# Soft-MoE dispatch and memory projection: plain fp32 products against three split fp32r products, with a reordered loop

## What was changed

In dispatch the normed slots and the turned input are each held as two fp32r parts, a high one and a remainder, and the logits are the sum of three products of parts (high by high, high by remainder, remainder by high). ScalarE makes the high part of each input tile and GpSimd the remainder, one tile ahead. On TensorE the logits of tile n now stand ahead of the transposes of tile n-1.

In the memory projection the weights of q, k, v and u are scaled by the norm's weight where it applies and split once; only the layer-normed tile is turned, and split; q, k and v come from it by three products each, and the norm's factor `sc` is applied as they leave PSUM. u is made turned, split, and compared with the turned input (128 columns) and with the segment sums, which VectorE takes from the turned tile in PSUM; the running mean is applied as a weighted row sum of that product. The elu is put together by VectorE (negative part), ScalarE (positive part and exp) and GpSimd (the sum).

```diff
...
-        sn_t = ph.sb("sn_t", [P, 2, E * P])
...
+        xw = ph.sb("xw", [P, 2, 2, 2, P], F32R)
...
 
-            for b in range(B):
-                gp.wait_ge(*mb_copied(b + 1))
+            def keep_lo(t):
+                b, n = t // N, t % N
+                gp.wait_ge(*x_hi(t + 1))
+                gp.tensor_tensor(xw[:, t % 2, 1], xt[b % 2][:, n], xw[:, t % 2, 0], ALU.subtract).then_inc(x_lo.sem, 1)
+
+            def below_max(b, n):
+                if n == 0:
+                    gp.wait_ge(*mb_copied(b + 1))
+                gp.wait_ge(*l_copied(b * N + n + 1))
+                gp.tensor_tensor(lg[b % 3][:, n], lg[b % 3][:, n], mb[:, :], ALU.subtract).then_inc(ld_done.sem, 1)
+
+            keep_lo(0)
+            for s in range(B + 1):
+                c = widest_in(s)
                 for n in range(N):
-                    gp.wait_ge(*l_copied(b * N + n + 1))
-                    gp.tensor_tensor(lg[b % 3][:, n], lg[b % 3][:, n], mb[:, :], ALU.subtract).then_inc(ld_done.sem, 1)
+                    if s * N + n + 1 < B * N:
+                        keep_lo(s * N + n + 1)
+                    if c is not None:
+                        below_max(c, n)
 
         @block.tensor
         def _(pe):
...
-                if e:
-                    pe.wait_ge(prep_a, e + 1)
+                if e > 1:
+                    pe.wait_ge(prep_l, e - 1)
                 for c in range(2):
-                    mm = pe.transpose(tp[:, c], emb[:, e, c * P:c * P + P], ident[:, :])
+                    mm = pe.transpose(tp[:, 4 * (e % 2) + c], emb[:, e, c * P:c * P + P], ident[:, :])
                 mm.then_inc(prep_p, 1)
-            pe.wait_ge(prep_a, E + 1)
+            pe.wait_ge(prep_l, E)
...
                 else:
                     pe.wait_ge(*l_copied(s * N + n - 1))
+                pe.wait_ge(*x_lo(s * N + n + 1))
                 for c2 in range(2):
...
+                    for m, (p, q) in enumerate(((0, 0), (0, 1), (1, 0))):
+                        for c in range(2):
+                            mm = pe.matmul(into[:, 4 * c2:4 * c2 + 4], xw[:, n % 2, p, c],
+                                           sn_t[:, q, c, c2 * 512:c2 * 512 + 512], start=m == 0 and c == 0,
+                                           stop=m == 2 and c == 1)
                 mm.then_inc(l_done.sem, 1)
 
             def turn_run(b):
@@ -986,12 +1006,12 @@
                 b, c, d = logits_in(s), widest_in(s), slots_of(s)
                 for n in range(N):
                     turned = (c, N - 1) if n == 0 else (b, n - 1)
+                    if b is not None:
+                        logits(b, n)
                     if turned[0] is not None:
                         if s >= 3:
                             pe.wait_ge(*slt_copied((s - 3) * E + (n or N) - 1 + (N if n else 0)))
                         turn_ec(*turned)
-                    if b is not None:
-                        logits(b, n)
                     if n == 0:
                         if c is not None:
...
@@ -1011,7 +1031,7 @@
             ac.activation(ss[:, :], ss[:, :], ACT.Sqrt).then_inc(prep_a, 1)
             for e in range(E):
                 ac.wait_ge(prep_p, e + 1)
-                ac.activation(sn_t[:, :, e * P:e * P + P], tp[:, 0:2], ACT.Copy).then_inc(prep_a, 1)
+                ac.activation(sn_t[:, 0, :, e * P:e * P + P], tp[:, 4 * (e % 2):4 * (e % 2) + 2], ACT.Copy).then_inc(prep_a, 1)
...
 
+            def keep_hi(t):
+                b, n = t // N, t % N
+                if n == 0:
+                    ac.wait_ge(*xt_in[b % 2](b // 2 + 1))
+                ac.wait_ge(*l_done(t - 1))
+                ac.activation(xw[:, t % 2, 0], xt[b % 2][:, n], ACT.Copy).then_inc(x_hi.sem, 1)
+
             def exp_row(b, n):
                 ac.wait_ge(*nmc_ready(b * N + n + 1))
                 ac.wait_ge(*ec_turned(b * N + n - 1))
...
 
+            keep_hi(0)
             for s in range(STEPS_D + 1):
                 b, c, d = logits_in(s), widest_in(s), slots_of(s)
                 for n in range(N):
                     if b is not None:
+                        if s * N + n + 1 < B * N:
+                            keep_hi(s * N + n + 1)
                         logit_tile(b, n)
                     if n and d is not None:
...
                 ve.tensor_tensor(emb[:, e], emb[:, e], gam[:, :], ALU.mult).then_inc(prep_v, 1)
+            for e in range(E):
+                ve.wait_ge(prep_a, e + 2)
+                ve.tensor_tensor(sn_t[:, 1, :, e * P:e * P + P], tp[:, 4 * (e % 2):4 * (e % 2) + 2],
+                                 sn_t[:, 0, :, e * P:e * P + P], ALU.subtract).then_inc(prep_l, 1)
...
@@ -1499,18 +1531,19 @@
         gsum = ph.sb("gsum", [P, 1])
         grec = ph.sb("grec", [P, 1])
         gate = ph.sb("gate", [P, 4, W1])
...
+                gp.wait_ge(*xn_done(t - 1))
+                gp.tensor_tensor(rs[:, u], v2[:, u], power[:, :], ALU.pow).then_inc(rs_done.sem, 1)
+                gp.wait_ge(*rs_done(t + 1))
+                gp.wait_ge(*pos_done(t - 3))
+                gp.tensor_tensor(sc[:, i % 4:i % 4 + 1], rs[:, u, 1:2], rs[:, u, 2:3], ALU.mult).then_inc(sc_made.sem, 1)
+
+            def add(t, k, i):
                 u = i % 2
...
+                gp.wait_ge(*eq_done(t + 1))
+                gp.wait_ge(*pos_done(t + 1))
+                gp.wait_ge(*stored[i % 4](quarter(k, i)))
+                gp.tensor_tensor(pqk[:, i % 4], pos[:, u], eq[:, u], ALU.add).then_inc(pqk_done.sem, 1)
+
+            staggered(gp, ALL, [(1, roots), (4, add)], R)
 
         @block.vector
         def _(ve):
-            ve.wait_ge(preset, 3)
-            ve.wait_ge(const_in, 8 * 16)
+            ve.wait_ge(preset, 4)
+            ve.wait_ge(const_in, 6 * 16)
+            for c in range(2):
+                ve.tensor_scalar(w_f[:, c, 0:3 * D], w_f[:, c, 0:3 * D], nw[:, c:c + 1], None, ALU.mult).then_inc(w_scaled, 1)
+            for c in range(2):
+                ve.wait_ge(w_hi, c + 1)
+                ve.tensor_tensor(w_s[:, 1, c], w_f[:, c], w_s[:, 0, c], ALU.subtract).then_inc(w_lo, 1)
 
             def stats(t, k, i):
                 u = i % 2
@@ -1621,46 +1665,55 @@
                 ve.bn_aggr(mv[:, u], stat[:, :]).then_inc(mv_done.sem, 1)
                 ve.wait_ge(*mv_done(t + 1))
                 ve.wait_ge(*rs_done(t - 1))
-
                 ve.tensor_scalar(v2[:, u, 0:1], mv[:, u, 1:2], LN_EPS, None, ALU.add)
+                ve.tensor_scalar(v2[:, u, 2:3], mv[:, u, 1:2], LN_EPS, None, ALU.add)
                 ve.tensor_scalar(v2[:, u, 1:2], mv[:, u, 1:2], 1 + RMS_EPS, RMS_EPS * LN_EPS, ALU.mult, ALU.add) \
                     .then_inc(v2_done.sem, 1)
 
             def norms(t, k, i):
                 u = i % 2
-                ve.wait_ge(*rs_done(t + 1))
+                ve.wait_ge(*sc_made(t + 1))
                 ve.wait_ge(*xn_stored[i % 4](quarter(k, i)))
-                ve.wait_ge(*projected(t - 3))
+                ve.wait_ge(*turned(t - 3))
                 ve.tensor_scalar(xn[:, i % 4], xt[:, i % 4], mv[:, u, 0:1], rs[:, u, 0:1], ALU.subtract, ALU.mult) \
                     .then_inc(xn_done.sem, 1)
...
+
+            def keep_lo(t, k, i):
+                ve.wait_ge(*x_hi(t + 1))
+                ve.tensor_tensor(xT[:, i % 4, 1], p_t[:, :, :], xT[:, i % 4, 0], ALU.subtract).then_inc(x_lo.sem, 1)
+                ve.wait_ge(*m_lo(t - 1))
+                ve.tensor_reduce(ms[:, i % 2], p_t[:, :, :].rearrange("p c (s t) -> p c s t", t=SEG), AX.X, ALU.add) \
+                    .then_inc(m_summed.sem, 1)
+
+            def below_zero(t, k, i):
                 u = i % 2
-
                 ve.wait_ge(*projected(t + 1))
...
+                ve.wait_ge(*eq_done(t - 1))
+                ve.tensor_scalar(neg[:, u], p_qk[u][:, :], sc[:, i % 4:i % 4 + 1], 0.0, ALU.mult, ALU.min) \
+                    .then_inc(neg_done.sem, 1)
+
+            def keep_u(t, k, i):
+                u = i % 2
+                ve.wait_ge(*u_hi(t + 1))
+                ve.tensor_tensor(uT[:, u, 1], p_u[:, :, :], uT[:, u, 0], ALU.subtract).then_inc(u_lo.sem, 1)
+
+            def keep_m(t, k, i):
+                ve.wait_ge(*m_hi(t + 1))
+                ve.tensor_tensor(mT[:, parity(k), 1, :, 2 * i:2 * i + 2].rearrange("p a c s -> p (a c) s"), ms[:, i % 2],
+                                 mT[:, parity(k), 0, :, 2 * i:2 * i + 2].rearrange("p a c s -> p (a c) s"), ALU.subtract) \
+                    .then_inc(m_lo.sem, 1)
+
+            def gates(t, k, i):
+                n = 2 * i + 1
+                g = gs[:, i % 4]
+                ve.wait_ge(*compared(t + 1))
                 ve.wait_ge(*gate_done(t - 3))
...
+                ve.tensor_tensor_reduce(junk[:, :], p_c[:, 0:P], ravg[:, :], 1.0, 0.0, ALU.mult, ALU.add, g[:, n:n + 1]) \
+                    .then_inc(cur_done.sem, 1)
                 if i:
-                    ve.tensor_copy(g[:, 0:n - 1], p_sc[:, 0:n - 1])
```

(170 more changed lines are left out.)

79 lines of the change are left out of this document (12 added, 67 removed).

## The program it belongs to

```python
# layer 0, dispatch (x here is the layer-normed input)
xn = rmsnorm(x, norm_gamma)
sn = rmsnorm(slot_embeds, slot_norm_gamma)
logits = jnp.einsum('bnd,esd->bnes', xn, sn)              # 1024 slots per token
dispatch = jax.nn.softmax(logits, axis=1)
combine = jax.nn.softmax(logits.reshape(b, n, e * s), axis=-1)
slots = jnp.einsum('bnd,bnes->besd', xn, dispatch)
...
# layer 1, memory attention (x here is the layer-normed input)
xn = x * jax.lax.rsqrt(jnp.mean(x * x, axis=-1, keepdims=True) + EPS) * norm_w
q, k, v = (proj(Wq), proj(Wk), proj(Wv))                  # xn @ W.T
pq = jax.nn.elu(q) + 1.0
pk = jax.nn.elu(k) + 1.0
...
m_stack = xc.mean(axis=2)                                 # mean of each segment of 64 tokens
m_current = (jnp.cumsum(xc, axis=2) / counts).reshape(B, T, D)
u = x @ Wu.T
sc_cached = jnp.einsum('btd,bnd->btn', u, m_stack) * scale
sc_cur = jnp.sum(u * m_current, axis=-1, keepdims=True) * scale
attn_w = jax.nn.softmax(jnp.concatenate([sc_cached, sc_cur], axis=-1), axis=-1)
```

## The kernel as it stood

| what | before |
|---|---|
| median of 3 runs | 4383.23 us (4376.25 to 4396.19) |
| the profiled execution | 4378.12 us, span 4376.5 us |
| granted TensorE clock over the span | 0.951 |
| PE busy | 3868.7 us (88%) |
| DVE busy | 2814.0 us (64%) |
| ACT busy | 1888.5 us (43%) |
| POOL busy | 1384.8 us (32%) |

### Profiler output for the unedited kernel

One profiled execution on the slowest core, in us unless ns is written; L12 is line 12 of the kernel. 1 busy time (PEld: TensorE's weight loads), 2 busy tenths in 40 slices (PEclk: granted clock), 3 DMA queues, 4 the chain that ended last, 5 costly groups with the idle time before them and its releaser, 6 DMA issues. The chain is left out here.

```text
span 4376.5 us, 85520 instructions
## 1 busy us (share of the span) xinstructions
PE 3868.7 (88%) x26448; PEld 2736.9 (63%) x26448; DVE 2814.0 (64%) x5176; ACT 1888.5 (43%) x3625; POOL 1384.8 (32%) x1724
## 2 busy tenths in 40 slices
PE   8959999999956999979989989999787875999998
PEld 5534444444423666669988877887566664677776
DVE  7968877777624555424434445665567675788887
ACT  4527777777733444336441113444232322333333
POOL 5532222222201332300000002221454543677776
PEclk9969999999978999989999999999899998999999
DMA  6874555544221232222227753444433332111111
GB/s 216 281 184 82 90 90 88 87 80 84 55 80 72 98 116 99 81 86 105 87 95 242 239 184 123 143 143 135 130 101 95 104 99 59 39 56 54 53 53 51
DMA packets 399195, 476.79 MB, mean 109 GB/s; under 512 B 91793, under 2 KB 302353, under 8 KB 397906
## 3 DMA queue, kind: packets, MB, share of 16 engines
q1 hardware_dynamic: 396754, 464.82, 37.9%
q0 software_dynamic: 2176, 8.39, 0.6%
HBM read 269.60 MB, written 201.88 MB: 108 GB/s over the span
## 5 line engine op out<-in xcount | busy, mean ns | idle before, releaser
L706 ACT ACTIVATE at_pt<-at_st 128x512 f32<-128x512 f32 x1152 | 625.4, 596 | 219.0 <-PE at_st L621 204.6
L743 DVE TENSOR_REDUCE at_parts<-at_sm 128x8 f32<-128x1024 f32 x320 | 390.4, 1220 | 154.8 <-PE at_sm L604 100.9
L573 POOL TENSOR_SCALAR_AFFINE_SELECT at_pt<-at_pt 128x256 f32<-128x256 f32 x512 | 198.9, 406 | 720.6 <-ACT at_pt L706 720.6
L621 PEld LDWEIGHTS at_st<-at_qs,at_ks 64*128 64x128 f32 x1536 | 134.9, 191 | 380.4 <-ACT at_pt L706 335.2
L621 PE MATMUL at_st<-at_qs,at_ks 64*128 64x512 f32 (+3 forms) x1536 | 294.8, 421 | 77.5 <-ACT at_pt L706 52.8
L741 DVE TENSOR_REDUCE at_parts<-at_sm 128x2 f32<-128x1024 f32 x256 | 312.6, 1221 | 32.2 <-PE at_sm L597 28.5
L638 PE MATMUL at_o<-at_pt,at_vs 128*32 128x512 f32 (+3 forms) x3072 | 327.8, 515 | 0.7 <-ACT at_nmt L695 0.4
L597 PE MATMUL at_sm<-at_ks,at_qs 48*128 48x128 f32 (+3 forms) x2304 | 275.3, 327 | 42.8 <-DMA at_ks<-s_qk_parts 28.2
L910 POOL TENSOR_TENSOR di_lg<-di_lg,di_mb 128x1024 f32<-128x1024 f32 x64 | 162.3, 2575 | 455.2 <-ACT di_mb L1032 455.2
L2135 DVE SCALAR_TENSOR_TENSOR rt_acc<-rt_p_r,rt_gt,rt_acc 128x256 f32<-128x256 f32 x512 | 247.1, 483 | 83.1 <-PE rt_p_r L2006 69.2
L597 PEld LDWEIGHTS at_sm<-at_ks,at_qs 48*128 48x128 f32 x2304 | 199.8, 202 | 89.0 <-DVE at_parts L743 42.9
(11 more groups left out here) (232 smaller groups left out, 8404.4 us busy)
## 6 DMA issues: line engine op xcount, KB each, us to landing
s_qk_parts<-pr_part_t SPq DMA_DIRECT2D x64, 512.0 KB, 5.0
s_ec_t<-di_ect SPq DMA_DIRECT2D x64, 512.0 KB, 2.6
mx_ect<-s_ec_t SPq DMA_DIRECT2D x64, 512.0 KB, 3.6
at_qs<-s_qk_parts SPq DMA_DIRECT2D x192, 128.0 KB, 4.3
at_ks<-s_qk_parts SPq DMA_DIRECT2D x192, 128.0 KB, 7.0
s_o_t<-at_ot SPq DMA_DIRECT2D x64, 256.0 KB, 2.3
mx_ot<-s_o_t SPq DMA_DIRECT2D x64, 256.0 KB, 3.8
s_v<-pm_vp SPq DMA_DIRECT2D x64, 256.0 KB, 2.3
```

The source lines that it names most:

```text
L621: mm = pe.matmul(st[(2 * n + par) % 3][:, at:at + w], ks[u][half(par, 64), r, j * P:j * P + P], qs[u][half(par, 64), r, q0:q0 + w], start= ...
L706: ac.activation(pt[n % NP][:, par], st[(2 * n + par) % 3][:, :], ACT.Exp, scale=DH ** -0.5) \
L743: ve.tensor_reduce(to[:, :, at:at + 3 * step_of + 1:step_of], sm[m % 2][:, :, :].rearrange("p a (x n) -> p a x n", n=P), AX.X, ALU.max).th ...
```

## Expected

The prediction took TensorE to bound both changed phases, with VectorE's loop then setting the memory projection's pace. Dispatch -90 and memory projection +30 summed to -60, so 4323 us, range 4265 to 4385.

## Measured

The edit cost 1.4% of the run time.

The change made the kernel slower: 4436.08 us in the median of four runs (4431.53 to 4462.35) against 4382.64 us before, where a fourth run has joined the three of the table above; the ratio is 1.0137, with a 95% interval of 1.0109 to 1.0164. The prediction was 4323 us with a range up to 4385.

What follows compares the result with a forecast made beforehand.

Steps and rivals of the forecast that it cites:

- TensorE bounds both phases before: Dispatch and memory projection: TensorE busy 453 of 480 and 395 of 400 us; a third idle only in dispatch's first batch.
- Memory projection, the loop: Memory projection: VectorE's in-order loop, 4.9 us work plus 1.4 and 0.7 us waits, takes 7.0 us a tile: +30 us.
- the likeliest case: Whole kernel: dispatch -90 us, memory projection +30 us, so 4323 us; faster by over 0.5% was given 0.80.
- the other side: GpSimd's add and VectorE slow each other: memory loop 8.2 us a tile (+109), dispatch gives only 55: 4437 us; slower 0.09.
- TensorE's own work: Memory projection: TensorE's work falls to some 5.2 us a tile, from 6.5 us a tile, so another loop sets the pace.
- Dispatch, the size of the split products: Dispatch: twelve fp32r passes replace eight fp32 passes per tile; 50 us taken of the 70 us difference.
- Dispatch, the new order: Dispatch: with logits ahead of transposes TensorE no longer waits through copy, maximum and exp; 40 of 33 + 27 us idle regained.
- the forecast of -90: Dispatch: 50 us from split products and 40 us of idle time, slot preparation costing a few us more: about -90 us.
- The sum: Whole kernel: -90 us in dispatch and +30 us in the memory projection make -60, so 4323 us.

Runs made afterwards that it cites:

- The best kernel measured here: Whole change, with the segment sums' copy ahead of Relu and Exp, GpSimd's add ahead of its roots, VectorE's norm behind the gates: 4310.53 us, ratio 0.9846.

## Looking back

### Why the prediction was wrong

The forecast was 4323 us, 60 less than before, and 4436.08 were measured, 53 more. The main cause of the slowdown is VectorE's in-order loop in the memory projection. It took 7.9 to 8.0 us a tile where the old phase, bound by TensorE, took 6.5. The largest piece of it is a 1.52 us wait per tile for ScalarE's copy of the segment sums, which stood behind Relu and Exp. With that copy alone moved ahead, the kernel took 4352.57 us in place of 4436.08 and ran faster than before the change. With dispatch as changed and the memory projection as it was, it took 4359.7 us: without the new memory projection nothing of the loss is left.

**TensorE bounds both phases before: right, but for two of dispatch's eight batches.** It was busy 408.99 of 410.40 us in the six batches where slots are summed, and 395 of 400 us in the middle of the memory projection. The prediction called only dispatch's first batch a third idle. The second was as well (50.2 busy of 75.7 us), and held nearly all of the 27 us of idle time in the stretch from 1340 to 1820 us, which the prediction took as one.

**Memory projection, the loop: mechanism right, size wrong.** The prediction made the loop 7.0 us a tile: 4.9 us of VectorE's work, 1.4 us of wait for the sums and 0.7 for the norm's factor, which GpSimd makes. The trace has waits of 1.52 and 0.79 to 0.88. The step that failed is the norm's length, taken as it was before: the likeliest case put at nothing what GpSimd's 512-wide add does to the VectorE operation beside it. The norm took 1.30 us on average in place of 0.41. The work without these 0.9 us was 4.2 us a tile (281.15 us busy for 55 tiles), the waits 2.5, and some 0.4 lay in gaps between instructions, which makes 8.0. The add had been named only in the sentence on the other side (8.2 us a tile, 109 us); the phase grew by 94 us, where the likeliest case said 30.

That the add is the cause is seen in three ways. In the changed kernel the first three norms, which no add has preceded, took 0.41 us, and the 61 others, all beside an add, 1.3 on average. With the add moved ahead of GpSimd's roots the norm came back to 413 ns, but a subtraction of 4 elements, now beside the add, rose from 164 to 1092 ns, and the kernel took 4452.17 us. With the add beside the gates' short operations and a wait, norm and subtraction were short at once (414 and 153 ns), and the row sum over PSUM that ran beside the add kept its 0.28 us. The old kernel's GpSimd had only a 256-wide product and a root here, so the 413 ns of its norm was a time without that neighbour. The Trainium skill (GPSIMD Engine Reference, section Key points) says that GpSimd shares its SBUF interfaces with VectorE and contends with VectorE instructions in a two-port mode or with two SBUF inputs. The Trainium skill (VectorE: DVE Perf Modes, section What auto-detection actually checks) puts an operation with a single source and its destination in SBUF into such a mode, where the outermost dimensions of both are even or equal. By that rule the norm (one SBUF source) and the subtraction (two SBUF sources) are delayed and reads of PSUM are not; the trace agrees, with 1302 and 1092 ns against the 0.28 us that did not change.

TensorE's own work was taken too low as well, at 5.2 us a tile. With the copy, the add and the norm all moved, TensorE went from one turn of its loop to the next in 5.7 us almost without a gap. This did not bear on the result, because VectorE's loop was longer.

**A slower clock as the cause: no.** TensorE had more instructions and a granted clock of 0.81 in that phase. But VectorE waited only 3.9 us in 440 for its products, and moving one small ScalarE copy took 83.5 us away and raised the clock to 0.91.

**Dispatch, the size of the split products: too large.** The prediction took 50 us from twelve fp32r products in place of eight fp32 passes. At a granted clock of 1.00 the twelve took 2.99 us a tile and the eight had taken 3.43 (1572.68 to 1576.11 us in the trace of before), 0.44 us or 28 us in all 64. Busy sums of groups, from which the 50 came, count the overlap of neighbouring groups, and they mix stretches of different clock; starts in the timeline do not.

**Dispatch, the new order: right for two batches, wrong for six.** The prediction took back 40 us of idle time by putting the logits ahead of the transposes. In the first two batches, where nothing else hid the chain from logits through copy, maximum and exp, TensorE's idle time fell by just these 40 us (57.2 to 17.2). The two batches became 70 us shorter, because busy time fell by 30 us too. Some 7 of the 30 are the shorter products of 16 tiles. For the rest the granted clock rose from 0.83 and 0.84 to 0.95 and 0.96; the prediction had no such term, and no run parts the order from the split there. The step that failed was to put the cost of the new order at nothing in the other six batches. There TensorE had no idle time to win. The old order had the logits between the transposes and the slot transposes that reuse their PSUM tile, and hid VectorE's copy (1.22 us) behind them. The new order put nothing there, and TensorE waited 1.41 us a tile, 67.5 us in all. With the old order restored for these batches alone, the stretch fell from 448.4 to 388 us and dispatch from 633.2 to 569.9, 95 us below its time before the change. That this comes near the forecast of -90 is in part luck: the products gave 28 of it and the idle time 40, and most of the rest is the busy time that fell with the higher clock.

**The sum.** -31 in dispatch and +94 in the memory projection make +63; the profiles' spans differ by 55 and the medians by 53, and dispatch began 9 us earlier in the profile after. The prediction's way to the other side ended at 4437 us, almost the measured time. It named the add's effect rightly, but the match is in part luck: its terms were +109 and -55.

### What to carry to other kernels

When work is moved off the engine that bounds a phase, write down the next engine's whole in-order loop with its waits, and look at each small copy that stands behind long operations of another engine: its place in the list is worth more than its length. Price a VectorE operation that works from SBUF to SBUF with its GpSimd neighbour of the new schedule, not of the old one; here the norm's 0.41 us became 1.30. Before an order is swapped on a saturated engine, ask what the old order was hiding; read the idle time of each stretch by itself, since the same swap won back 40 us of idle time where the engine had waited and added 66 where it had not. The best kernel measured here, at 4310.53 us, still has the new order in all of dispatch; no run joins it with the old order where slots are summed.

### What the runs showed of the hardware that was not expected

- A VectorE subtraction of 128 x 4 elements from two SBUF tiles took 1092 ns on average while GpSimd added 128 x 512 elements, and 153 to 164 ns otherwise. A scaling of 9 elements from SBUF to SBUF that started beside the add took 1141 ns on average, against 232 without it. A row sum that read PSUM kept its 0.28 us beside the same add.
- The granted clock did not follow TensorE's busy share: it was 1.00 in dispatch with 380.8 of 448.4 us busy and a 1.4 us wait in every tile, and 0.81 in the memory projection with 450.9 of 505 us busy. In the memory projection with the sums copied early it was 0.91 (402.1 of 442), and with all three moves 0.95 (379.9 of 410).
- Twelve split fp32r products of 512 columns took 2.99 us in dispatch from the first start to the next instruction, 249 ns each, at a granted clock of 1.00. With the transposes ahead of them they took 2.88 us (1607.02 to 1609.90), 240 ns each.
